# A projection of heads: who adds the bias of the values, who stores them, and from where the rest of a key block is taken

### What does this kernel compute?

```python
qkv = x @ W_qkv.T + b_qkv
qkv = qkv.reshape(B, S, 3, H, Hd).transpose(2, 0, 3, 1, 4)
q, k, v = (qkv[0], qkv[1], qkv[2])
scores = jnp.einsum('bhqd,bhkd->bhqk', q, k) / math.sqrt(Hd)
...
probs = jax.nn.softmax(scores + bias[None], axis=-1)
out = jnp.einsum('bhqk,bhkd->bhqd', probs, v)
out = out.transpose(0, 2, 1, 3).reshape(B, S, D)
return out @ W_out.T + b_out
```

### What does the change do?

The values are copied from PSUM to `V_all` by ScalarE without bias; the bias is added per partition when `output_projection` takes the turned rows out of PSUM, in two operations of 512 columns rather than one copy of 1024. For key blocks, `rest` is computed as (PSUM + bias) - high part by one VectorE operation with its source in PSUM; `whole` is written only for the blocks whose norms are measured and for those of queries, after the high part. PE now waits for these readers before it writes a bank again.

```diff
-                    act.activation(whole[:, m%2, :], p_qk[:, m%2, :], ACT.Identity, bias=bias,
-                            scale=scale).then_inc(whole_ready, 1)
                     if m >= PART_SLOTS: act.wait_ge(stored[m%PART_SLOTS], 16*(m//PART_SLOTS))
                     act.activation(parts[:, m%PART_SLOTS, 0, :], p_qk[:, m%2, :], ACT.Identity, bias=bias,
                             scale=scale).then_inc(high_ready, 1)
+
+                    if f < 2 or m in measured:
+                        n = wholes.index(m)
+                        if n >= 2: wait_for_readers(act, wholes[n-2])
+                        act.activation(whole[:, n%2, :], p_qk[:, m%2, :], ACT.Identity, bias=bias,
+                                scale=scale).then_inc(whole_ready, 1)
+                    for t in values_beside(c, m): store_values(t)
+                for t in values_after(c): store_values(t)
...
+            def store_values(t):
+                act.wait_ge(v_ready, t+1)
+                act.copy(values_of(V_all, t)[:, :, 0:HD], p_v[:, t%3, 0:DIM].rearrange("p (h d) -> p h d", d=HD)).then_inc(v_stored, 1)
...
-                dve.tensor_tensor(rest[:, m%2, :], whole[:, m%2, :], parts[:, m%PART_SLOTS, 0, :],
-                        ALU.subtract).then_inc(split, 1)
+                if f < 2:
+                    dve.tensor_tensor(rest[:, m%2, :], whole[:, n%2, :], parts[:, m%PART_SLOTS, 0, :],
+                            ALU.subtract).then_inc(split, 1)
+                else:
+                    dve.scalar_tensor_tensor(rest[:, m%2, :], p_qk[:, m%2, :], bq[:, f:f+1], parts[:, m%PART_SLOTS, 0, :],
+                            ALU.add, ALU.subtract).then_inc(split, 1)
...
-                    dve.wait_ge(v_ready, TPC*c+t+1)
-                    dve.tensor_tensor(values_of(V_all, TPC*c+t)[:, :, 0:HD],
-                            p_v[:, (TPC*c+t)%3, 0:DIM].rearrange("p (h d) -> p h d", d=HD),
-                            bv[:, :].rearrange("p (h d) -> p h d", d=HD), ALU.add).then_inc(v_stored, 1)
...
 def output_projection(...)
-            act.copy(aT[:, :, :], p_turn[:, :, :]).then_inc(aT_ready, 1)
+            for k in range(2):
+                act.activation(aT[:, k, :], p_turn[:, k, :], ACT.Identity, bias=values_bias[:, k:k+1]).then_inc(aT_ready, 1)
```

More of the change, by code:

```diff
@@ L1272, in load @@
         sp.dma_start(ready['bq'][:, :], D['b_qk1']).then_inc(self.next_loaded, 16)
-        sp.dma_start(ready['bv'][:, :], D['b_v1'].unsqueeze(0).to_broadcast([P, DIM])).then_inc(self.next_loaded, 16)
+        sp.dma_start(ready['bv'][:, :], D['b_v1']).then_inc(self.next_loaded, 16)
         sp.wait_ge(self.next_loaded, 48)
@@ L1494, in sem @@
         def sem(name): return ctx.enter_context(nc.semaphore(name))
-        w_high, w_low, bq, quarter_bias, bv, ident = (ready[n] for n in ('w_high', 'w_low', 'bq', 'quarter_bias', 'bv', 'ident'))
+        w_high, w_low, bq, quarter_bias, ident = (ready[n] for n in ('w_high', 'w_low', 'bq', 'quarter_bias', 'ident'))
         normed = sb("normed2", [P, 2, TPC, DIM])
@@ L1532, in project_heads, with values_beside, values_after @@
         measured_by = lambda m: sum(n <= m for n in measured)
+        wholes = [m for m, (c, f) in enumerate(blocks) if f < 2 or m in measured]
+        def values_beside(c, m):
+            return [TPC*c+in_chunk(c).index(m)]
+        def values_after(c):
+            return range(TPC*c+len(in_chunk(c)), TPC*(c+1))
         key_rows, query_rows, slope_diag, behind, first_loaded = score_rows
@@ L1575, in _ @@
                         n = measured_by(m)-1
-                        pool.wait_ge(whole_ready, m+1)
+                        w = wholes.index(m)
+                        pool.wait_ge(whole_ready, w+1)
                         if n >= 2: pool.wait_ge(norm_ready, n-1)
-                        pool.tensor_tensor(squares[:, n%2, :], whole[:, m%2, :], whole[:, m%2, :], ALU.mult).then_inc(squared, 1)
+                        pool.tensor_tensor(squares[:, n%2, :], whole[:, w%2, :], whole[:, w%2, :], ALU.mult).then_inc(squared, 1)
                     pool.wait_ge(split, 2*(m+1))
@@ L1594, in features @@
             def features(m, c, f):
-                if m >= 2: pe.wait_ge(high_ready, m-1)
+                if m >= 2:
+                    pe.wait_ge(high_ready, m-1)
+                    if m-2 in wholes: pe.wait_ge(whole_ready, wholes.index(m-2)+1)
+                    if blocks[m-2][1] >= 2: pe.wait_ge(split, 2*(m-2)+1)
                 terms = [(a, b, k) for k in range(2) for a, b in ((w_high, x_high), (w_high, x_low), (w_low, x_high))]
@@ L1634, in split_x, with wait_for_readers @@
                 for k in range(2): act.copy(x_high[:, c%2, k, :], p_turn[:, k, :]).then_inc(x_high_ready, 1)
+            def store_values(t):
+                act.wait_ge(v_ready, t+1)
+                act.copy(values_of(V_all, t)[:, :, 0:HD], p_v[:, t%3, 0:DIM].rearrange("p (h d) -> p h d", d=HD)).then_inc(v_stored, 1)
+            def wait_for_readers(act, m):
+                if blocks[m][1] < 2: act.wait_ge(split, 2*m+1)
+                if m in measured: act.wait_ge(squared, measured_by(m))
             take_root(act, deviation)
@@ L1638, in _ @@
             for c in range(CHUNKS):
+                if c == 0: act.wait_ge(ones_ready, 2)
                 for m in in_chunk(c):
@@ L1643, in _ @@
                     act.wait_ge(qk_ready, m+1)
-                    if m >= 2: act.wait_ge(split, 2*(m-1))
-                    if m >= 2 and measured_by(m-2): act.wait_ge(squared, measured_by(m-2))
-                    act.activation(whole[:, m%2, :], p_qk[:, m%2, :], ACT.Identity, bias=bias,
-                            scale=scale).then_inc(whole_ready, 1)
                     if m >= PART_SLOTS: act.wait_ge(stored[m%PART_SLOTS], 16*(m//PART_SLOTS))
@@ L1671, in split_block @@
                 if m >= 2: dve.wait_ge(last_ready, m-1)
-                dve.tensor_tensor(rest[:, m%2, :], whole[:, m%2, :], parts[:, m%PART_SLOTS, 0, :],
-                        ALU.subtract).then_inc(split, 1)
+                f = blocks[m][1]
+                if m in wholes:
+                    n = wholes.index(m)
+                    dve.wait_ge(whole_ready, n+1)
+                if f < 2:
[4 more added lines that the diff above has]
+                            ALU.add, ALU.subtract).then_inc(split, 1)
                 dve.wait_ge(split, 2*m+1)
@@ L1695, in _ @@
                     if t < len(mine): split_block(mine[t])
-                    dve.wait_ge(v_ready, TPC*c+t+1)
-                    dve.tensor_tensor(values_of(V_all, TPC*c+t)[:, :, 0:HD],
-                            p_v[:, (TPC*c+t)%3, 0:DIM].rearrange("p (h d) -> p h d", d=HD),
-                            bv[:, :].rearrange("p (h d) -> p h d", d=HD), ALU.add).then_inc(v_stored, 1)
                     if t >= 2 and t-2 < sum(m in measured for m in mine): take_norm([m for m in mine if m in measured][t-2])
                 if c+2 < CHUNKS: split_x(c+2)
-            dve.wait_ge(v_stored, TILES)
             dve.wait_ge(norm_taken, len(measured))
@@ L1791, in turn_weights, with output_projection @@
     return beside
-def output_projection(nc, X, attn, sums, ident, out_weights):
+def output_projection(nc, X, attn, sums, ident, out_weights, values_bias):
     with ExitStack() as ctx:
@@ L1825, in _ @@
             pe.wait_ge(loaded, 16*2)
-            pe.wait_ge(aT_ready, 1)
+            pe.wait_ge(aT_ready, 2)
             for t in range(OWN_TILES):
@@ L2780, in program @@
         missed = lasting("missed", [P, 1])
-        tables = dict(ident=lasting("ident_all", [P, P]), bq=lasting("b_qk1", [P, 4]), bv=lasting("b_v1", [P, DIM]),
+        tables = dict(ident=lasting("ident_all", [P, P]), bq=lasting("b_qk1", [P, 4]), bv=lasting("b_v1", [P, 2]),
                 b1=lasting("b1", [P, 4*DIM//P]), b2=lasting("b2", [P, DIM]), quarter_bias=lasting("quarter_bias", [P, 2]))
@@ L2832, in program @@
         quantised_time.close()
-        output_projection(nc, X, attn, sums, ident, out_weights)
+        output_projection(nc, X, attn, sums, ident, out_weights, tables['bv'])
         quantised_feed_forward(nc, D, X, sums, moments, inv_dev, ident, gateT, upT, downT)
@@ L2963, in layout @@
              w1=c(I['L0_ffn_w1']), b1=columns(I['L0_ffn_b1']), w2=c(I['L0_ffn_w2']), b2=c(I['L0_ffn_b2']),
-             w_qkv1=c(I['L1_attn_W_qkv'].T), b_qk1=columns(I['L1_attn_b_qkv'][:2*DIM]), b_v1=c(I['L1_attn_b_qkv'][2*DIM:]),
+             w_qkv1=c(I['L1_attn_W_qkv'].T), b_qk1=columns(I['L1_attn_b_qkv'][:2*DIM]), b_v1=columns(I['L1_attn_b_qkv'][2*DIM:]),
              w_out1=c(I['L1_attn_W_out'].T), b_out1=c(I['L1_attn_b_out']),
```

### What does the profiler show before the change?

One profiled execution on the slowest core, in us unless ns is written; L12 is line 12 of the kernel. 1 busy time (PEld: TensorE's weight loads), 2 busy tenths in 40 slices (PEclk: granted clock), 3 DMA queues, 4 the chain that ended last, 5 costly groups with the idle time before them and its releaser, 6 DMA issues. The chain is left out here.

```text
span 1027.5 us, 21706 instructions; the slowest of 8 cores (1025.1 to 1027.5 us)
## 1 busy us (share of the span) xinstructions
PE 924.2 (90%) x8683; PEld 691.7 (67%) x8683; DVE 617.6 (60%) x1309; ACT 597.5 (58%) x804; POOL 438.2 (43%) x497
## 2 busy tenths in 40 slices
PE   2667999999999999979999999879899999998583
PEld 1556888888888888867899999867732322434352
DVE  4677777777777777666655565379910090412684
ACT  1564666666666666635445555034499899896221
POOL 3564666666666666541320000034505277800241
PEclk9888999999999999989999999979999999999797
DMA  8100000000000030010000000016648864200000
GB/s 248 54 11 7 14 16 12 12 13 12 12 12 12 12 95 7 2 37 2 1 1 2 1 1 1 1 59 163 180 102 158 122 101 81 54 1 16 0 1 24
DMA packets 39964, 42.62 MB, mean 41 GB/s; under 512 B 10228, under 2 KB 33544, under 8 KB 39744
## 3 DMA queue, kind: packets, MB, share of 16 engines
q1 hardware_dynamic: 30928, 34.46, 13.7%
q0 software_dynamic: 8928, 6.70, 3.8%
HBM read 33.49 MB, written 7.60 MB: 40 GB/s over the span
## 5 line engine op out<-in xcount | busy, mean ns | idle before, releaser
L633 ACT ACTIVATE f_probs<-pf_scores 128x768 f32<-128x768 f32 (+2 forms) x136 | 105.3, 775 | 139.4 <-PE pf_scores L542 137.1
L2546 ACT ACTIVATE probs<-scores 128x1536 f32<-128x1536 f32 x126 | 175.5, 1444 | 17.7 <-PE scores L2490 9.3
L444 POOL TENSOR_TENSOR f_probs<-f_probs,seen 128x512 f32<-128x512 f32 x128 | 146.9, 1168 | 37.1 <-ACT f_probs L633 37.1
L542 PE MATMUL pf_scores<-queries_high,f_key_parts 128*128 128x384 f32 (+2 forms) x272 | 95.8, 354 | 20.8 <-DVE queries_low L768 10.6
L2512 PE MATMUL out_strips<-probs,V_all 128*32 128x512 f32 (+2 forms) x792 | 101.7, 582 | 0.0
L542 PE MATMUL pf_scores<-queries_low,f_key_parts 128*128 128x384 f32 (+2 forms) x272 | 91.6, 339 | 0.0
L565 PE MATMUL pf_out<-f_probs,f_values 128*32 128x128 f32 x3072 | 89.7, 273 | 0.0
L565 PEld LDWEIGHTS pf_out<-f_probs,f_values 128*32 128x32 f32 x3072 | 85.2, 110 | 5.7 <-issue 0.4
L739 DVE TENSOR_TENSOR f_products<-pf_qk,f_turns 128x512 f32<-128x512 f32 x132 | 81.8, 681 | 5.3 <-PE pf_qk L493 5.3
L461 POOL TENSOR_TENSOR x_low<-x_whole,x_high 128x256 fp32r<-128x256 f32 x34 | 28.8, 847 | 130.4 <-issue 104.3
L1409 DVE TENSOR_TENSOR h_low<-hidden,h_high 128x512 fp32r<-128x512 f32 x64 | 55.6, 872 | 41.1 <-ACT h_high L1371 40.6
(11 more groups left out here) (288 smaller groups left out, 2482.3 us busy)
## 6 DMA issues: line engine op xcount, KB each, us to landing
k_parts<-parts SPq DMA_DIRECT2D x16, 384.0 KB, 4.3
key_rows<-k_parts SPq DMA_DIRECT2D x48, 128.0 KB, 5.8
f_turns<-in_turned SPq DMA_DIRECT2D x34, 128.0 KB, 2.1
X<-in_x SPq DMA_DIRECT2D x8, 512.0 KB, 11.4
ffn_weights<-in_w SPq DMA_DIRECT2D x2, 1024.0 KB, 10.0
query_rows<-q_parts SPq DMA_DIRECT2D x24, 64.0 KB
ffn_weights<-in_w_qkv SPq DMA_DIRECT2D x2, 512.0 KB, 11.0
key_rows<-in_kpos SPq DMA_DIRECT2D x8, 128.0 KB, 3.4
```

Source lines behind the costliest of these rows:

```text
L444: pool.tensor_tensor(met, met, seen[:, side, table:table+1, :].to_broadcast([P, 4, P]), ALU.mult).then_inc(masked, 1)
L542: mm = pe.matmul(p_scores[:, head, q], keys[:, n%3, pair, head, :], queries[:, pair, head].rearrange("p s q -> p (s q)")[:, q], start=m == ...
L633: act.activation(probs[:, n%4, 2*pair:2*pair+2, slots[0]:slots[-1]+1, :].rearrange("p h s q -> p h (s q)"), p_scores[:, :, slots[0]*P:(slo ...
L2546: act.activation(probs[:, n%4, 0:(end-first)*BANK], scores[:, n%2, 0:end-first, :].rearrange("p a b -> p (a b)"), ACT.Exp).then_inc(exps_d ...
```

### What were the times without the change?

| What | Number |
|---|---|
| time of the kernel (median of 3) | 1029.11 us |
| time of the profiled execution | 1029.31 us |
| its span in the profile | 1027.5 us |
| busy over the span: PE, DVE, ACT, POOL | 90%, 60%, 58%, 43% |
| the projection stage, about | 666 to 744 us |
| 720 to 735 us (15 us inside it): busy PE, DVE, ACT, POOL | 14.46, 14.62, 7.22, 7.08 us |
| granted PE clock there | 1.00 of full speed |

### What was predicted before the run?

VectorE was taken to pace the projection stage, then PE at about 7.0 us a chunk. Savings of 4.5, 1.33 and about 1.2 us, against 0.3 more, made 6.7 us less: 1022.4 us, range 1019.8 to 1025.8.

### Faster or slower?

Run time stayed within half a per cent, down by 0.23%.

The kernel after the change takes 1026.42 us (median of 12 runs, 1025.1 to 1029.19), the kernel before beside it 1029.22 us. The ratio of the two is 0.9977, with a 95% interval of 0.9968 to 0.9986: about 2.4 us faster (0.0023 times 1029.22), where 6.7 us were forecast. The time is 0.6 us above the stated range. Two of the twelve executions of the kernel before (1058.72 and 1115.13 us) were in a slower state of the chip and are left out of the ratio, but not of the median. (The profiled execution after took 1029.19 us, the longest of the twelve; its slowest core spans 1027.2 us.)

What follows compares the result with a forecast made beforehand.

Steps and rivals of the forecast that it cites:

- the stated range: Whole kernel: the forecast time of 1022.4 us was given a range of 1019.8 to 1025.8 us.
- the sum: Whole kernel: savings of 4.5, 1.33 and about 1.2 us in the projection stage, against 0.3 more, make 6.7 us less.
- VectorE sets the pace, and PE will once it is relieved, at about 7.0 us for a chunk: Projection stage: VectorE limits chunks at 7.66 us; relieved, it needs about 5.2, and PE limits them at about 7.0.
- 0.65 us in each of seven chunks, 4.5 us: Projection stage: each of chunks 1 to 7 gets 0.65 us shorter, 4.5 us in all.
- PE's wait for VectorE to reduce the norms in chunk 0, 1.33 us: Projection stage, chunk 0: the wait of 1.33 us for the norms is counted as saved.
- The trail of VectorE at the end, 1.2 us: End of the projection stage: about 1.2 us saved, as VectorE no longer trails PE by three stores of 413 ns.
- The long rest loses 0.8 us once it reads from PSUM: Projection stage, one key block: its rest of 1.53 us, beside a GpSimd operation, falls to about 0.7, 0.8 us less.
- The output projection, 0.3 us more: Output projection: a copy of 1013 ns that PE waits for becomes two operations of about 0.65 us, 0.3 us more.
- ScalarE has room: Projection stage: ScalarE goes from 3.7 to 4.7 us per chunk, losing a block read (about 0.7), gaining four copies.
- the strongest way to a slower kernel: Projection stage: ScalarE's in-order wait for a slot's DMA stalls PE; with chunks of 8.0 us, the kernel takes about 1031.5.
- The attention should start earlier by that much and keep its own length: Attention behind the projection stage: starts 6.7 us earlier at unchanged length, limited by ScalarE and PE, first keys loaded well before.

### Why was the prediction right in its direction and missed in size?

**The main cause of the measured outcome.** The kernel became 2.4 us faster, not 6.7, mainly because the projection stage became as fast as PE and then ran into its four slots of output; a smaller part is that the sum was too large. The queue that issues the DMA stores of key blocks also issues the loads of queries and keys for the attention. At 7.66 us for a chunk (a chunk is 512 of the 4096 tokens), a slot was always free again when ScalarE needed it; at 7.01 us it isn't, on six of eight cores, for 0.7 to 7.0 us in all.

ScalarE works in a fixed order, so a long wait stops the high part (the first of the three parts that a block is stored in), the squares behind it and then PE. Waits of 0.5 to 2.7 us in the middle of the stage were taken up by ScalarE's own idle time, waits of 2.3 to 2.5 us in the last chunks made the stage of cores 0 and 5 1.3 to 1.4 us longer, and those of 3.2 us, on cores 6 and 7, left PE idle for 1.8 us and brought its clock down for the next chunk. These two cores have the longest stages, 71.1 and 72.0 us.

With six slots and nothing else changed, the kernel took 1023.93 us where it takes 1026.42, the waits were gone and the stage took 67.4 to 67.6 us on every core; six slots in the kernel before changed nothing (1.0006, 0.9990 to 1.0022). With the attention's loads moved behind the stores the waits were gone too, with four slots. Not all of the 2.5 us between four and six slots is in the cores' spans, though: the slowest core's span, as the median of the executions, fell by 2.0 us. What the rest is stays open. And the profiled execution is the longest of the twelve, with a slowest span of 1027.2 us where the eleven others have 1021.2 to 1024.5, so that its waits cost more than the usual ones do.

One late store, followed through on core 7: its block was complete at 703.6 us (the last part, on GpSimd), but the queue was issuing the loads of queries and their tables until 707.1, so it was issued at 707.22; six loads of keys followed from 709.16; the DMA engines had a share of 1.00 over the chunk from 709.76; and ScalarE went on at 715.10, 7.9 us after the issue. The Trainium skill, "DMA: Bandwidth & Descriptors", section "Queues, rings and completion order", states that each DMA engine takes the descriptors of one queue in the order of its ring. By that, a store stands on each engine behind the loads that were issued ahead of it. The trace agrees as far as the landings go: 12.7 us at the longest with loads between the stores, at most 6.2 without. Whether the loads ahead of this store or those issued behind it held it longer, no row tells.

**VectorE sets the pace, and PE will once it is relieved, at about 7.0 us for a chunk: right.** Measured 7.01 us, with PE busy 7.01 of it. The room left on VectorE was overstated: it was to need 5.2 us of a chunk and was busy for 6.47.

**The sum for the stage, 7.0 us less: 1.4 us too large on the mean.** With six slots, so without the new wait, the stage is 5.2 us shorter on core 7 and 5.7 on the mean of the cores (73.2 to 67.5). The terms, on core 7:
- 0.65 us in each of seven chunks, 4.5 us: it was 3.3. Only the five intervals from the turn at 689.59 to the last one gain 0.65. In the last two chunks VectorE has no rows left to normalise, so VectorE no longer set the pace there: from the start of the last turn to PE's end there were 13.3 us before and are 13.3 now.
- PE's wait for VectorE to reduce the norms in chunk 0, 1.33 us: it fell to 0.80 only, and the stretch from the first turn to the third became 0.3 us shorter (18.7 to 18.4). That it fell so little is put down to the chain of GpSimd and VectorE that makes the norms; no run isolates it.
- The trail of VectorE at the end, 1.2 us: it was 1.6. From the end of PE's last matmul to the closing memset there were 2.4 us (741.29 to 743.65) and now are 0.8 (737.08 to 737.86). The forecast had it from three stores of values that VectorE no longer makes. But with the values alone moved to ScalarE the trail was still 1.7 us (core 7), and with the key blocks alone changed 1.5; it takes both to bring it to 0.8.

**The long rest loses 0.8 us once it reads from PSUM: right for the operation, wrong for the engine.** The rest is VectorE's subtraction of a block's high part. The rests fell from 20.2 us to 11.9 + 3.0 on core 7. But in the same stage the casts went from 8.4 to 10.6 us and the normalising from 13.4 to 14.5, as GpSimd's operations now met those. The change of the key blocks alone left the time where it was (0.9994, 0.9980 to 1.0008), and the change of the values alone gave the kernel's time of both (1026.29 us against 1026.42). In the stage the key blocks are worth something beside the values: on cores without a wait it took 68.2 and 68.5 us with the values alone and 67.3 to 67.6 with both. Whether that would show in the kernel's time once the slots are enough, no run tells.

**The output projection, 0.3 us more: right.** 1013 ns became 1.3 us.

**ScalarE has room: right on the average, and that was the trap.** The forecast had it at 4.7 us of 7.0, and measured are 4.42. It named the wait for a slot as the strongest way to a slower kernel, but as all or nothing, a chunk of 8.0 us throughout, and gave it no part in the likeliest case. The step that failed is this one: the sum and the range held no term for a wait in some chunks on some cores, and it cost 2.5 to 3 us. The second step that failed is the size of the sum, above: without the waits the kernel gained about 5.3 us (0.0051 times 1029), not 6.7. On the two cores where PE stood idle the price was larger than the idle time of 1.8 us, since behind it the granted clock went down (0.83 over the chunk that followed): on core 6 one wait of 3.2 us made the stage 3.5 us longer than with six slots.

**"The attention should start earlier by that much and keep its own length": right on the mean, wrong for the slowest core.** With six slots the mean span of the cores fell from 1026.4 to 1019.6 us, 6.8 us less, but the span of the slowest from 1027.5 to 1022.0, 5.5 us less. About 0.7 of the 6.8 us is no gain of the stage: its first turn began that much earlier on the mean (668.8 against 669.4 us). The cores end further apart than before, 6.6 us against 2.4. They begin the stage 4 us apart in both kernels (667.6 to 671.5 before, 666.4 to 670.6 with six slots). From the end of the stage to the end of the span they needed 282.7 to 285.0 us before and 281.3 to 284.4 now. Part of that is the granted clock: behind the stage core 4 had 1.00 from 738 to 800 us and cores 0 and 7 had 0.97, and from the end of the stage to the first copy of the output projection core 4 needed 208.4 us and core 7 209.9. Their stages were 67.4 and 67.6 us. That the earlier end of the stage is what set the clock free on some cores is argued only; no run isolates it.

### What carries over to other kernels?

When a stage is about to run at another engine's pace, recount every wait that showed no idle time before: ring buffers, store slots, the queue behind them. A wait with no idle time in the profile has slack of unknown size, and it is read from the landing times of its DMA (in the kernel before 8.7 us at the longest on core 7, 9.4 over all cores) plus what the queue issues ahead of it, against the distance of reuse in the new pace; the mean load of the engine says nothing of it. Count a saving per iteration only for the iterations that the relieved engine paces: here five of the seven that were counted. A wait costs nothing while it fits into its engine's own idle time, so look at the longest one and not at the sum. And the time of a program on many cores is its slowest core: a long wait on two of eight cores takes from the gain of all.

### What did the runs show of the hardware?

- VectorE and GpSimd hold each other up, operation by operation. A cast of 512 columns from SBUF took 0.43 us, and 0.83 to 1.27 beside a GpSimd operation on SBUF; a subtraction of two SBUF tensors took 0.68, and 1.53 beside one. GpSimd's own operation took 1.17, and 1.54 where it started inside a subtraction of VectorE. The rest with its main source in PSUM took 0.74 with GpSimd's operation on top of it (709.28 beside 709.44) and as much without. The Trainium skill, "SBUF — State Buffer", section "SBUF: two separate sides", states that the two engines share a pair of ports as an exclusive lock that a VectorE operation with two SBUF inputs or in a 2-port mode takes for its whole length. The traces agree: the long operations of VectorE end 0.3 to 0.5 us after GpSimd's (710.88 against 710.61, 713.22 against 712.68), and the rest from PSUM is spared. Here, taking one such operation out of the way moved the wait to the next.
- Idle time of about 1.8 us in PE in the middle of a full stage was followed by a lower granted clock (0.83 and 0.84 over the 8.34 us from 718.94), on cores 7 and 6, the two that had it at this place; core 5, which had no idle time there, had 1.00, and so had core 7 with six slots.
- Cores that run the same program on the same sizes differed in their waits for DMA from 0 to 7.0 us.
